# One copy of the attention weights on another engine, and half of the feed-forward weight loads on another queue

### What is the reference?

```python
x = x + ga * attn(layernorm(x) * (1 + ca) + sa)       # x: (4, 4096, 1024), 16 heads of 64
x = x + gb * ffn(layernorm(x) * (1 + cb) + sb)

def attn(h):                       # per head
    att = softmax((h_head @ w_att_val) @ h_head.T / 8)
    o = att @ (h @ wv_w.T + wv_b)_head
    return o @ out_w.T + out_b

def ffn(h):                        # inner width 4096; weights in three levels, activations in 8 bits
    gate = silu(act_quant(h) @ weight_quant(w_gate).T)
    up = act_quant(h) @ weight_quant(w_up).T
    return act_quant(gate * up) @ weight_quant(w_down).T
```

### Which lines change?

In attention the copy of `p32` to `phi` is a ScalarE activation in every iteration, no longer a VectorE copy in every second one. In the feed-forward part all loads of `wus` are issued by GpSimd, and of the two `wds` buffers the second one is loaded by GpSimd too; `wgs` and the first `wds` buffer stay with SyncE. Sizes, buffers and the order of the program are as they were.

```diff
-                        if i % 2 == 0:
-                            sc(lambda e, pp4=pp4: e.activation(
-                                phi[pp4][:], p32[pp4][:], AF.Copy),
...
-                        else:
-                            dve(lambda e, pp4=pp4: e.tensor_copy(
-                                phi[pp4][:], p32[pp4][:]),
...
+                        sc(lambda e, pp4=pp4: e.activation(phi[pp4][:], p32[pp4][:],
+                                                           AF.Copy),
+                           [f"p32_{pp4}", f"phi{pp4}"], [f"phi{pp4}"],
+                           tag=f"phic{pair}_{thq}_{kc}")
...
-                        dma("sync", lambda e, ot=ot, wpar=wpar, c=c: e.dma_start(
+                        dma("gpsimd", lambda e, ot=ot, wpar=wpar, c=c: e.dma_start(
                             out=wus[wpar][:, c * 512:(c + 1) * 512],
                             in_=d_wq[1][c, :, ot * 512:(ot + 1) * 512]),
...
-                            dma("sync", lambda e, oh=oh, c=c, cc2=cc2, wp=wp: e.dma_start(
-                                out=wds[wp][:, c * 512:(c + 1) * 512],
-                                in_=d_wq[2][cc2, :, oh * 512:(oh + 1) * 512]),
+                            dma("sync" if wp == 0 else "gpsimd",
+                                lambda e, oh=oh, c=c, cc2=cc2, wp=wp: e.dma_start(
+                                    out=wds[wp][:, c * 512:(c + 1) * 512],
+                                    in_=d_wq[2][cc2, :, oh * 512:(oh + 1) * 512]),
                                 reads=[f"wds{wp}", "d_wdq"], writes=[f"wds{wp}"],
```

More of the change, by code:

```diff
@@ L752, in emit_scores @@
                            tag=f"exp{pair}_{thq}_{kc}")
-                        if i % 2 == 0:
-                            sc(lambda e, pp4=pp4: e.activation(
-                                phi[pp4][:], p32[pp4][:], AF.Copy),
-                               [f"p32_{pp4}", f"phi{pp4}"], [f"phi{pp4}"],
-                               tag=f"phic{pair}_{thq}_{kc}")
-                        else:
-                            dve(lambda e, pp4=pp4: e.tensor_copy(
-                                phi[pp4][:], p32[pp4][:]),
-                                [f"p32_{pp4}", f"phi{pp4}"], [f"phi{pp4}"],
-                                tag=f"phiv{pair}_{thq}_{kc}")
+                        sc(lambda e, pp4=pp4: e.activation(phi[pp4][:], p32[pp4][:],
+                                                           AF.Copy),
+                           [f"p32_{pp4}", f"phi{pp4}"], [f"phi{pp4}"],
+                           tag=f"phic{pair}_{thq}_{kc}")
                         dve(lambda e, pp4=pp4: e.tensor_tensor(
```

### What did one profiled run look like?

How to read it: one execution, slowest core, us unless ns; L and a number is a source line. 1 busy time by engine, 2 the same in 40 slices (tenths; PEclk the granted TensorE clock), 3 DMA queues, 4 the chain that set the end, 5 groups by cost and what they waited for, 6 DMA issues and landing times.

```text
span 8481.3 us, 60603 instructions; the slowest of 8 cores (8408.5 to 8481.3 us)
## 1 busy us (share of the span) xinstructions
PE 4340.7 (51%) x19208; PEld 1607.5 (19%) x19208; DVE 3483.5 (41%) x3289; ACT 1832.6 (22%) x1756; POOL 107.2 (1%) x205
## 2 busy tenths in 40 slices
PE   5332269000588667857884887444433433433433
PEld 1110024000122222312331332121111111111111
DVE  1436532333566556645663666444211211211211
ACT  0010000000355445534552555200000000000000
POOL 0100000001000000000000000000000000000000
PEclk7665579555798888978996898777766766766776
DMA  4722122432100000010001000111232232232232
GB/s 149 249 86 88 61 91 92 155 119 99 38 18 5 29 11 19 3 33 8 18 3 37 4 3 4 47 54 57 84 95 75 84 96 73 86 95 75 89 93 70
DMA packets 359866, 550.69 MB, mean 65 GB/s; under 512 B 41474, under 2 KB 305282, under 8 KB 342148
## 3 DMA queue, kind: packets, MB, share of 16 engines
q1 hardware_dynamic: 304996, 353.58, 13.6%
q0 software_dynamic: 25888, 125.85, 4.4%
q10 hardware_dynamic: 28672, 67.39, 2.2%
HBM read 454.11 MB, written 92.54 MB: 64 GB/s over the span
## 4 chain that ended last, share of the span: by engine, by line
DMA 36%; PE 28%; DVE 22%; ACT 7%; issue 5%; SPq 1%; DVEq 0%; POOL 0%; ACTq 0%; POOLq 0%
DMA wus<-d_wuq 12%; DMA wds<-d_wdq 9%; PE o_psA L733 5%; PE s_ps L718 5%; PE o_psB L733 4%; DMA vg<-d_v 4%; PE vps L631 4%; ACT p L748 3%; ACT phi L754 3%; DVE plo L763 3%; DVE sumr L784 2%; PE o_ps L882 2%; DMA qwb<-wdT 2%; DMA qwb<-wgT 2%; DVE phi L759 2%
## 5 line engine op out<-in xcount | busy, mean ns | idle before, releaser
L748 ACT ACTIVATE p<-s_ps,negCp 128x1024 f32<-128x1024 f32 x1024 | 1138.6, 1113 | 2165.8 <-PE s_ps L718 1083.4
L763 DVE TENSOR_TENSOR plo<-p,phi 128x1024 bf16<-128x1024 f32 x1024 | 1254.6, 1225 | 704.0 <-ACT phi L754 647.9
L733 PE MATMUL o_psA<-phi,vg 128*65 128x512 bf16 x2048 | 817.0, 399 | 1016.6 <-DVE plo L763 706.9
L718 PE MATMUL s_ps<-qg,kg 64*128 64x512 bf16 x6144 | 875.1, 393 | 35.7 <-DMA qg<-d_q 19.6
L1020 PE MATMUL g_ps<-wgs,kq2T 128*128 128x512 bf16 x1024 | 471.9, 461 | 814.6 <-DMA wus<-d_wuq 720.5
L733 PE MATMUL o_psB<-phi,vg 128*65 128x512 bf16 x2048 | 791.4, 386 | 0.0
L1102 PE MATMUL dn_ps<-wds,kq3T 128*128 128x512 bf16 x1024 | 341.9, 509 | 529.8 <-DMA wds<-d_wdq 529.8
L1030 ACT ACTIVATE sil<-g_ps,gsc 128x512 f32<-128x512 f32 x128 | 88.0, 687 | 2299.3 <-PE u_ps L1023 2299.3
L1034 DVE TENSOR_SCALAR upv<-u_ps,usc 128x512 f32<-128x512 f32 x128 | 96.1, 751 | 1151.6 <-PE u_ps L1023 1151.6
L754 ACT ACTIVATE phi<-p 128x1024 bf16<-128x1024 f32 x512 | 540.9, 1056 | 55.1 <-ACT p L748 10.8
L733 PEld LDWEIGHTS o_psA<-phi,vg 128*65 128x65 bf16 x2048 | 228.4, 112 | 1581.4 <-issue 1477.7
(11 more groups left out here) (175 smaller groups left out, 3458.0 us busy)
## 6 DMA issues: line engine op xcount, KB each, us to landing
wgs<-d_wgq SPq DMA_DIRECT2D x512, 128.0 KB, 2.3
wus<-d_wuq SPq DMA_DIRECT2D x512, 128.0 KB, 2.4
wds<-d_wdq SPq DMA_DIRECT2D x512, 128.0 KB, 2.1
qwb<-wgT POOLq DMA_DIRECT2D x32, 1024.0 KB, 7.2
qwb<-wuT POOLq DMA_DIRECT2D x32, 1024.0 KB, 6.4
qwb<-wdT POOLq DMA_DIRECT2D x64, 512.0 KB, 3.8
wm<-wmod SPq DMA_DIRECT2D x16, 1536.0 KB, 7.8
d_v<-vaug ACTq DMA_DIRECT2D x64, 260.0 KB, 2.2
```

The lines of the kernel that those rows point to most:

```text
L718: last = e.matmul(s_ps[par][:, hh * 512:(hh + 1) * 512], kg[lp][p2][base:base + 64, kc * 128:(kc + 1) * 128], qg[rp][p2][base:base + 64, q ...
L733: last = e.matmul(ops_[:], vg[lp][:, hcol:hcol + 65], rt[:, hh * 512:(hh + 1) * 512], start=(pi == 0 and kc == 0), stop=(pi == 2 and kc == ...
L748: sc(lambda e, par=par, pp4=pp4: e.activation(p32[pp4][:], s_ps[par][:], AF.Exp, bias=negCp[:, pair:pair + 1], scale=0.125), [f"sS{par}", ...
L763: dve(lambda e, pp4=pp4: e.tensor_tensor(plo[pp4][:], p32[pp4][:], phi[pp4][:], op=AL.subtract), [f"p32_{pp4}", f"phi{pp4}", f"plo{pp4}"], ...
```

### How long did it take before?

| | before |
|---|---|
| time, two runs | 8475.95 and 8988.98 us |
| profiled execution, its time | 8482.91 us |
| its span (slowest core) | 8481.3 us |
| TensorE matmul busy | 4340.7 us (51%) |
| VectorE busy | 3483.5 us (41%) |
| ScalarE busy | 1832.6 us (22%) |
| chain that ended last | DMA 36%, TensorE 28%, VectorE 22%, ScalarE 7% |
| of it, loads of `wus` and of `wds` | 12% and 9% |
| mean granted TensorE clock, slowest core | 0.742 |

### Faster or slower?

Run time went up by 1.6%.

The change makes the kernel slower: the ratio of the time after to the time before is 1.0159, with a 95% interval of 1.0141 to 1.0177. The shortest runs are 8603.57 us after and 8470.57 us before; the profiled execution after took 8636.9 us, with a span of 8635.4 us. On a part of the executions of either kernel one half of the chip runs at a lower clock; those are left out of the ratio.

The account below looks back on a forecast made before the run. Weight chunks, each waiting for the one before to land, were taken to set the feed-forward pace, and attention to keep its 2.17 us period. 8476 - 180 (down) - 75 (gate and up) + 15 (attention) = about 8235 us, range 8040 to 8480.

Parts of the forecast that it names:

- the estimate of 2.4 us for a chunk of 128 KB on GpSimd's queue: Feed-forward loads: 2.4 us per 128 KB chunk moved to GpSimd, reckoned from 256 KB landing in 2.3 us.
- engines shared and a slower issue: Feed-forward loads on GpSimd's queue: the reasons given for estimating 2.4 us a chunk, from a 2.3 us landing of 256 KB.
- The other side: Feed-forward: at 3.2 us a GpSimd chunk, gate and up cost 333 us more, down 22; about 8845 us; slower by over 2%: 0.14.
- The down product: Feed-forward: two buffers load side by side, a pair costing 25.1 us instead of 30.8; over 32 pairs about 180 us saved.
- The base of 15.4 us a buffer: Down product before: one in-order queue issues chunks 1.93 us each, so a buffer of eight takes 15.4 us.
- The gate and up products: Feed-forward: GpSimd's chain sets the pace, 19.2 us an inner tile against about 20.4; over 64 tiles about 75 us saved.
- Attention: Copy on ScalarE every iteration: fits the present 2.17 us period, VectorE's idle time is worth nothing; 15 us of loss allowed.

### Why was the prediction wrong?

Forecast was a gain of about 240 us, 8235 us with a range of 8040 to 8480; the kernel became 1.59% slower, 8603.57 us in its shortest run.

**The main cause of the measured outcome** is the chain of loads of the up weights (`wus`) on GpSimd's queue: each of the eight chunks of a buffer is issued only when the one before has landed, and such a link takes about 3.2 us there, where it took about 2.4 us on SyncE's queue next to the loads of the gate weights (`wgs`). This raises the gate and up products from 174.8 to 200.8 us a round on core 0; as a mean over the eight cores they lost 207 us over the eight rounds. With these loads alone put back on SyncE, the kernel took 0.9926 times the time before (0.9886 to 0.9966); with them left on GpSimd's queue, but none waiting for another to land, 0.9901 times (0.9867 to 0.9935), the products back at 176.9 us a round on core 0.

**The step that failed** is the estimate of 2.4 us for a chunk of 128 KB on GpSimd's queue, taken from a landing of 2.3 us for 256 KB. The landing was nearly right: 2.7 us in the gate and up products, 2.3 to 2.4 us in the down product. But the landing counts from the issue, and a link of the chain also holds the time from the end of the wait to the issue: 0.03 us on SyncE, 0.48 us on GpSimd. The trace before held that number, in the chain of waits at 2108 us, on another GpSimd transfer:

```profile
2107.36 1.24 DVE qwq L387
2108.60 0.02 issue
2108.64 0.48 issue
2109.13 0.53 POOL d_wdq L392
```

VectorE's result is there at 2108.60, and GpSimd issues at 2109.13. With 2.7 + 0.5 = 3.2 us a link the sum turns: 8 x 8 x 3.2 = 205 us a round of gate and up products, not 154. The estimate's second half, "engines shared and a slower issue", named the right things and put them at 0.1 us together above the 2.3 us.

The Trainium skill, page "DMA: Bandwidth & Descriptors", section "Anatomy of one DMA — SWDGE (gpsimd) path", fits 2.0 us plus the bytes over 436e3 for one transfer of this path. For 128 KB that would be an estimate of 2.3 us. By that fit the trace agrees for the transfer in the down product (2.27 and 2.33 us) and has 0.4 us more where two chains run at once (2.7 us). The 0.48 us before the issue comes on top of these landings.

**The other side** was named, with the size that was measured: a chunk at 3.2 us from one issue to the next. The price given for it, 8845 us, was too high because the base was too low and the down product was taken to gain nothing: gate and up products took 174.8 us a round before, 21.9 us an inner tile, not 20.4, a figure that no row of the trace before gave (8 x 2.4 is 19.2).

**The down product** was to gain 180 us and gained 59 on core 0 (105.9 to 98.5 us a round), 66 as a mean over the cores. The mechanism was right: the two buffers load side by side, and with all its loads back on SyncE the down product took 107.8 us a round again. Its size was off by the same link. In the chain of waits after, with SyncE's queue at rest:

```profile
6934.28 2.27 DMA wds<-d_wdq
6936.55 0.02 issue
6936.57 0.02 POOLq L109
6936.59 0.48 issue
6937.07 2.33 DMA wds<-d_wdq
...
6939.93 3.53 DMA wds<-d_wdq
```

That is 2.79 us for the first link and 6939.93 - 6937.07 = 2.86 us for the second; the third landed only after 3.53 us, and the median over this core's down products is 2.91 us. Eight links of 2.91 us and the 5.9 us of matmuls are 29.2 us a pair of buffers where 25.1 was reckoned, so that 32 pairs would gain 51 us and not 180; the second half of one down product, two pairs, took 59.3 us after and 64.3 us before. The base of 15.4 us a buffer (8 x 1.93) was about right, although a link of SyncE's chain took longer than 1.93 us, 2.07 + 0.06 us:

```profile
6821.77 2.07 DMA wds<-d_wdq
6823.84 0.02 issue
6823.86 0.02 SPq L109
6823.87 0.03 issue
6823.90 2.01 DMA wds<-d_wdq
```

The first chunk of a buffer is issued 0.41 us after the last one of the other buffer, without waiting for that one to land. So from the issue of one buffer's last chunk to that of the next it took 15.4 and 15.5 us in this stretch:

```profile
6801.53 0.32 SPq L1093
...
6816.97 0.32 SPq L1093
...
6832.49 0.32 SPq L1093
```

**The gate and up products** were to gain 75 us and lost 207 as a mean over the cores: here the two chains already ran side by side on one queue, so the second queue had nothing to make parallel, and only the longer link was left.

**Attention** was to lose 15 us and lost 12 as a mean over the cores. ScalarE does the exponential and the copy back to back in 2.17 us, the period that TensorE has anyway. VectorE's busy time in this stretch fell from 2238.90 to 1927.40 us on core 0 and bought nothing.

### What carries over to other kernels?

Ask of a second queue what it makes parallel: where two chains of loads already overlap on one queue, moving one of them changes only the price of a link. Take that price from the chain of waits, from issue to issue, with the time from the wait's end to the issue in it, and not from the landing column; for a load that waits for the one before it, GpSimd's queue cost 3.2 us against 2.4 here. The other way is to take the wait away: eight loads with a name each made up the whole loss, on the same queue. Separate names with all these loads on SyncE's queue were not tried.

### What did the runs show of the hardware beyond the forecast?

- On GpSimd 0.48 us passed between the end of a wait and the issue of a DMA, on SyncE 0.03 us. Without a wait between them, eight issues took 4.23 us, 0.53 us each, so the lag does not come on top of every issue.
- The first bytes also come later. In slices of 0.25 us, a load of 128 KB alone on GpSimd's queue, issued at 6934.28 us, moved its first bytes in the slice from 6935.50 us, 1.2 to 1.5 us later; one alone on SyncE's queue in the kernel before, issued at 6821.77, from 6822.50 us, 0.7 to 1.0 us later. These are the GB/s of all slices, from 6934 us after and then from 6820 us before. The Trainium skill, page "DMA: Bandwidth & Descriptors", section "Specifications", gives about 1 us and about 0.6 us to the first byte; the trace agrees with the order and roughly with the gap, and each of its times, counted from the issue, is longer.

```profile
GB/s 0 0 0 0 0 0 197 229 99 0 0 0 0 0 0 0 0 164 279 82 0 0 0 0 0 0 0 0 0 0 33 16 98 147 82 180 0 0 0 0
```

```profile
GB/s 0 0 82 262 164 16 0 0 0 0 12 82 254 176 0 0 0 0 0 49 184 266 25 0 0 0 0 25 70 315 115 0 0 0 0 0 29 147 320 29
```

- The transfer itself was not the slower part on GpSimd's queue in two of three loads. In these slices the first two of the three lone loads on GpSimd's queue moved all their bytes within three slices each, and those on SyncE's queue within four, for the same 128 KB. The third, issued at 6939.93 us, took six slices and landed only after 3.53 us; what slowed it stays open.
